# Moving row statistics, rounding and clipping of an attention and feed-forward pipeline from VectorE to ScalarE and GpSimd, with the loop written out

## The edit

The first half's loop is written out: all 20 steps are straight code. On x1, mean and variance (batch statistics on VectorE) become a sum and a sum of squares on ScalarE with four small GpSimd operations for the deviation, and the normalised rows xb are made by ScalarE. The subtraction of the rounding constant, which ends each rounding, goes from VectorE to ScalarE for the two inputs qg, qu and for the intermediate qi. Clipping of the intermediate and its product with the smoothing row go from VectorE to GpSimd, at the start of its step. The query rows are no longer normalised: GpSimd scales the query weights by the reciprocal deviation, TensorE multiplies the mean column by these weights, and ScalarE turns that into the bias of the query copy. The buffers xn2 (once shared with xsu) and qx are handled accordingly.

```diff
-def steps(eng, tiles, lag, step):
-    lead = lag + 2
-    for i in range(lead):
-        step(i, i % 2, i // 2)
-    with eng.Fori(lead // 2, tiles // 2 - 1) as turn:
-        for parity in range(2):
-            step(turn * 2 + parity, parity, turn)
-    for i in range(tiles - 2, tiles + lag):
+def steps(tiles, lag, step):
+    for i in range(tiles + lag):
         step(i, i % 2, i // 2)
...
-            prod, xsi, qi, xn2 = uact, gact, inter, xs[1]
+            prod, xsi, qi = uact, gact, inter
+            wqs, qbias = simp, small_a[:, 4:5]
...
-                def rstd(g, n, count):
-                    pool.wait_ge(S[f"var_{g}"], count)
-                    pool.tensor_tensor(stats[n][:, 15:16], stats[n][:, 14:15], half[:], ALU.pow) \
-                        .then_inc(S[f"rstd_{g}"], 1)
+                def query_weights(t):
+                    pool.wait_ge(S["var_c"], t + 1)
+                    pool.tensor_tensor(sc[:, 15:16], sc[:, 14:15], half[:], ALU.pow).then_inc(S["rstd_c"], 1)
+                    pool.wait_ge(S["rstd_c"], t + 1)
+                    pool.wait_ge(S["context_done"], min(t + 3, T))
+                    pool.tensor_scalar(wqs[:], wq[:], sc[:, 15:16], 1.0, ALU.mult, ALU.mult).then_inc(S["wqs_ready"], 1)
+                def mean_b(t):
+                    pool.wait_ge(S["b_sum"], t + 1)
+                    pool.tensor_tensor(sb_[:, 1:2], sb_[:, 0:1], neg_inv[:], ALU.mult).then_inc(S["b_mean"], 1)
+                def deviation_b(t):
+                    pool.wait_ge(S["b_square"], t + 1)
+                    pool.tensor_tensor(sb_[:, 3:4], sb_[:, 2:3], pos_inv[:], ALU.mult).then_inc(S["b_order"], 1)
+                    pool.wait_ge(S["b_order"], 3 * t + 1)
+                    pool.tensor_tensor(sb_[:, 4:5], sb_[:, 3:4], epsc[:], ALU.add).then_inc(S["b_order"], 1)
+                    pool.wait_ge(S["b_order"], 3 * t + 2)
+                    pool.tensor_tensor(sb_[:, 5:6], sb_[:, 4:5], half[:], ALU.pow).then_inc(S["b_order"], 1)
+                    pool.wait_ge(S["b_order"], 3 * t + 3)
+                    pool.tensor_tensor(sb_[:, 6:7], sb_[:, 1:2], sb_[:, 5:6], ALU.mult).then_inc(S["b_ready"], 1)
...
+                    if DD:
+                        pool.wait_ge(S["silu_ready"], d + 1)
+                        if positive(d):
+                            pool.wait_ge(S["qiT_done"], d)
+                        pool.tensor_scalar(inter[:], sig[:], LIMIT, -LIMIT, ALU.min, ALU.max) \
+                            .then_inc(S["inter_ready"], 1)
+                        pool.wait_ge(S["inter_ready"], d + 1)
+                        pool.tensor_tensor(xsi[:], inter[:], ii[:], ALU.mult).then_inc(S["xsi_ready"], 1)
                     if B:
                         pool.wait_ge(S["xb_ready"], b + 1)
                         for n, inv in enumerate((ig, iu)):
                             if positive(b * 2 - 1 + n):
                                 pool.wait_ge(S["qx_ready"], b * 2 - 1 + n)
-                            if n and positive(d):
-                                pool.wait_ge(S["q_done"], d)
                             pool.tensor_tensor(xs[n][:], xb[:], inv[:], ALU.mult).then_inc(S["xs_ready"], 1)
                     if live(a + 1, T):
                         mean_a(a + 1)
                     if DD:
                         pool.wait_ge(S["y_read"], d + 1)
                         pool.tensor_tensor(x2[p][:], x2[p][:], x1[p][:], ALU.add).then_inc(S["x2_ready"], 1)
-                        rstd("c", 2, d + 1)
+                        query_weights(d)
...
-                        rstd("b", 1, a + 1)
+                        mean_b(a)
+                        deviation_b(a)
                     if DD:
                         if C:
...
                         pool.wait_ge(S["kz0_ready"], HEADS * (d + 1))
                         masks(KH, UP, "kz1_ready")
...
+                def sum_b(t, q):
+                    act.wait_ge(S["x1_ready"], t + 1)
+                    if positive(t):
+                        act.wait_ge(S["b_ready"], t)
+                        act.wait_ge(S["xs_ready"], 2 * t)
+                        act.wait_ge(S["xb_ready"], t)
+                    act.activation(xb[:], x1[q][:], ACT.Identity, accum_out=sb_[:, 0:1]).then_inc(S["b_sum"], 1)
+                def square_b(t, q):
+                    act.wait_ge(S["b_mean"], t + 1)
+                    act.wait_ge(S["b_sum"], t + 1)
+                    act.activation(xb[:], x1[q][:], ACT.Square, bias=sb_[:, 1:2], accum_out=sb_[:, 2:3]) \
+                        .then_inc(S["b_square"], 1)
+                def normalise_b(t, q):
+                    act.wait_ge(S["b_ready"], t + 1)
+                    act.wait_ge(S["b_square"], t + 1)
+                    act.activation(xb[:], x1[q][:], ACT.Identity, bias=sb_[:, 6:7], scale=sb_[:, 5:6]) \
+                        .then_inc(S["xb_ready"], 1)
                 def step(i, p, turn):
                     (a, b, d, c, e), (A, B, DD, C, E) = tiles_of(i)
                     if isinstance(i, int) and i == 0:
                         sum_a(0, 0, 1)
                         square_a(0, 0)
                         normalise_a(0, 0)
+                    if B:
+                        normalise_b(b, 1 - p)
...
+                        if DD and s == 1:
+                            act.wait_ge(S["xsi_rounded"], d + 1)
+                            act.activation(qi[:], xsi[:], ACT.Identity, bias=unroundc[:]).then_inc(S["qi_ready"], 1)
...
+                                act.wait_ge(S["xs_rounded"], 2 * b + n + 1)
+                                if positive(2 * b - 1 + n):
+                                    act.wait_ge(S["qT_done"], 2 * b - 1 + n)
+                                act.activation(qx[n][:], xs[n][:], ACT.Identity, bias=unroundc[:]) \
+                                    .then_inc(S["qx_ready"], 1)
...
+                        if A and s == 7:
+                            sum_b(a, p)
                         if DD and s == 7:
                             act.wait_ge(S["q_done"], d + 1)
+                            if positive(d):
+                                act.wait_ge(S["q_copied"], d)
+                            act.activation(qbias, sbank[:, 0, QC:QC + 1], ACT.Identity, bias=bqc[:],
+                                           scale=-HD ** -0.5).then_inc(S["qbias_ready"], 1)
+                            act.wait_ge(S["qbias_ready"], d + 1)
                             if C:
                                 act.wait_ge(S["s_done"], (c + 1) * NB)
-                            act.activation(qsb[:], big1[:], ACT.Identity, bias=bqc[:], scale=HD ** -0.5) \
+                            act.activation(qsb[:], big1[:], ACT.Identity, bias=qbias, scale=HD ** -0.5) \
                                 .then_inc(S["q_copied"], 1)
+                        if A and s == 7:
+                            square_b(a, p)
                         if s == 7 and live(a + 1, T):
                             normalise_a(a + 1, 1 - p)
...
-                    if B:
-                        dve.wait_ge(S["rstd_b"], b + 1)
-                        if positive(2 * b):
-                            dve.wait_ge(S["xs_ready"], 2 * b)
-                        normalise(xb[:], x1[1 - p][:], 1).then_inc(S["xb_ready"], 1)
...
-                            dve.wait_ge(S["silu_ready"], d + 1)
-                            dve.tensor_scalar(inter[:], sig[:], LIMIT, -LIMIT, ALU.min, ALU.max) \
-                                .then_inc(S["inter_ready"], 1)
-                            dve.wait_ge(S["inter_ready"], d + 1)
-                            dve.tensor_tensor(xsi[:], inter[:], ii[:], ALU.mult).then_inc(od.sem, od.up())
-                            dve.wait_ge(od.sem, od.count())
+                            dve.wait_ge(S["xsi_ready"], d + 1)
                             dve.tensor_reduce(small_b[:, 8:9], xsi[:], AX.X, ALU.max,
...
-                        if DD and s == 1:
-                            dve.wait_ge(S["xsi_rounded"], d + 1)
-                            if positive(d):
-                                dve.wait_ge(S["qiT_done"], d)
-                            dve.tensor_scalar(qi[:], xsi[:], ROUND, None, ALU.subtract).then_inc(S["qi_ready"], 1)
...
-                        if B and s in (3, 4):
-                            n = s - 3
-                            dve.wait_ge(S["xs_rounded"], 2 * b + n + 1)
-                            if positive(2 * b - 1 + n):
-                                dve.wait_ge(S["qT_done"], 2 * b - 1 + n)
-                            dve.tensor_scalar(qx[n][:], xs[n][:], ROUND, None, ALU.subtract) \
-                                .then_inc(S["qx_ready"], 1)
...
-                        if DD and s == 6:
-                            dve.wait_ge(S["rstd_c"], d + 1)
-                            if positive(d):
-                                dve.wait_ge(S["q_done"], d)
-                            normalise(xn2[:], x2[p][:], 2).then_inc(S["xn2_ready"], 1)
```

(49 more changed lines are left out.)

## What the kernel has to compute

```python
x = x + tanh(g_xattn[0]) * L0_xattn(ctx, ctx, layernorm(x))      # tiles of 128 rows x 1024: x1
x = x + tanh(g_ffn[0]) * L0_ffn(layernorm(x))                    # x2
x = x + tanh(g_xattn[1]) * L1_xattn(layernorm(x), ctx)           # x3
x = x + tanh(g_ffn[1]) * L1_ffn(layernorm(x))                    # second half of the kernel

def L0_ffn(x):                        # quantised: row scale, round, clip, product with integer weights
    x = x.astype(bfloat16)
    qg, sg = dynamic_quant(x, inv_gate); qu, su = dynamic_quant(x, inv_up)
    inter = clip(silu(quant_gemm(qg, sg, ...)) * quant_gemm(qu, su, ...), -10, 10).astype(bfloat16)
    qi, si = dynamic_quant(inter, inv_inter)
    return quant_gemm(qi, si, w_down, s_wdown)

def dynamic_quant(x, inv_smooth):
    xs = x * inv_smooth
    scale = max(max(abs(xs), axis=-1) / 127, 1e-8)
    return clip(round(xs / scale), -127, 127), scale

def L1_xattn(x, cond, ...):           # 8 heads of 16 channels, a window of 16 positions
    q = Wq @ x + bq; k = Wk @ cond + bk; v = Wv @ cond + bv
    return Wo @ (softmax over the window of q.k / 4, times v) + bo
```

## Baseline

| what | before |
|---|---|
| median of 3 runs | 1652.43 us (1650.27 to 1655.01) |
| the profiled execution: time | 1647.64 us |
| its span | 1645.8 us |
| mean granted TensorE clock | 0.947 |
| TensorE busy, whole span | 1471.2 us (89%) |
| VectorE busy | 842.4 us (51%) |
| ScalarE busy | 482.8 us (29%) |
| GpSimd busy | 454.5 us (28%) |
| TensorE busy from 180 to 260 us (steps written out) | 74.17 of 80 us |
| VectorE busy there | 76.68 of 80 us |
| TensorE busy from 340 to 420 us (in the loop) | 70.03 of 80 us |
| VectorE busy there | 70.81 of 80 us |

### One profiled run, no edit

How to read it: one execution, slowest core, us unless ns; L and a number is a source line. 1 busy time by engine, 2 the same in 40 slices (tenths; PEclk the granted TensorE clock), 3 DMA queues, 4 the chain that set the end, 5 groups by cost and what they waited for, 6 DMA issues and landing times.

```text
span 1645.8 us, 33574 instructions
## 1 busy us (share of the span) xinstructions
PE 1471.2 (89%) x13348; PEld 922.5 (56%) x13458; DVE 842.4 (51%) x1782; ACT 482.8 (29%) x719; POOL 454.5 (28%) x538
## 2 busy tenths in 40 slices
PE   6568999898989998746999999999999999999995
PEld 3334555454545554324667666676676766666763
DVE  1368999898989998754553132131231311311202
ACT  1344455444544443212550211202212112121110
POOL 1156655555556666500221000000000000000100
PEclk9789999899999999967999999999999999999998
DMA  9322333333333322234651101011010020110101
GB/s 354 115 95 78 99 99 105 92 94 92 97 90 97 103 63 56 59 116 145 204 188 39 40 0 66 11 38 38 0 51 25 0 76 0 38 38 1 52 1 38
DMA packets 94841, 123.13 MB, mean 75 GB/s; under 512 B 13328, under 2 KB 71696, under 8 KB 94736
## 3 DMA queue, kind: packets, MB, share of 16 engines
q1 hardware_dynamic: 86672, 99.76, 19.5%
q10 hardware_dynamic: 8064, 21.85, 3.5%
HBM read 84.86 MB, written 18.87 MB: 63 GB/s over the span
## 4 chain that ended last, share of the span: by engine, by line
PE 51%; DVE 1%; issue 1%; ACT 1%; DMA 0%; POOLq 0%; POOL 0%; DVEq 0%; SPq 0%
PE ub L1358 25%; PE yb L1375 24%; PE xbank L1318 1%; PE lb L1338 1%; DVE xT L1194 0%; ACT hT L1137 0%; DVE st L1162 0%; ACT hf L1133 0%; ACT rl L1129 0%; PE lb L1347 0%; DMA x_tiles<-x_scratch 0%; DMA inv_up_or_beta<-in_up_w 0%; DVE hT L1234 0%; POOLq L922 0%; DVE x3o L1179 0%
## 5 line engine op out<-in xcount | busy, mean ns | idle before, releaser
L1234 DVE TENSOR_TENSOR hT<-hf,hT 128x512 bf16<-128x512 f32 x80 | 59.8, 747 | 538.4 <-ACT hT L1137 538.4
L1358 PE MATMUL ub<-xT,up_hi 128*128 128x256 bf16 x2048 | 254.9, 273 | 0.0
L1375 PE MATMUL yb<-down_hi,hT 128*128 128x512 bf16 x961 | 242.0, 379 | 3.3
L1358 PEld LDWEIGHTS ub<-xT,up_hi 128*128 128x128 bf16 x2048 | 200.4, 98 | 36.8
L404 POOL TENSOR_SCALAR kz<-kp,headmask 128x528 f32<-128x528 f32 (+1 forms) x256 | 195.3, 783 | 0.0
L1129 ACT ACTIVATE rl<-ub 128x512 f32<-128x512 f32 x64 | 38.1, 595 | 451.5 <-PE ub L1358 451.5
L1375 PEld LDWEIGHTS yb<-down_hi,hT 128*128 128x128 bf16 x1024 | 99.0, 98 | 103.8
L914 PE MATMUL pvbank<-vbd,probsT 128*32 128x68 f32 x4096 | 96.9, 234 | 47.4 <-DVE pvn L621 38.7
L1358 PE MATMUL ub<-xT,up_lo 128*128 128x256 bf16 x1024 | 132.7, 273 | 0.0
L1375 PE MATMUL yb<-down_lo,hT 128*128 128x512 bf16 x512 | 131.4, 379 | 0.0
L914 PEld LDWEIGHTS pvbank<-vbd,probsT 128*32 128x32 f32 x4096 | 76.1, 112 | 81.7 <-issue 68.8
(11 more groups left out here) (201 smaller groups left out, 2297.5 us busy)
## 6 DMA issues: line engine op xcount, KB each, us to landing
vbd<-vt SPq DMA_DIRECT2D x512, 34.0 KB, 1.9
x_tiles<-x_scratch SPq DMA_DIRECT2D x32, 512.0 KB, 3.3
x_tiles<-in_x SPq DMA_DIRECT2D x16, 512.0 KB, 3.8
ctxa<-in_ctx SPq DMA_DIRECT2D x16, 512.0 KB, 4.8
ctxT<-in_ctxT SPq DMA_DIRECT2D x16, 512.0 KB, 4.4
ctxc<-in_ctx SPq DMA_DIRECT2D x16, 512.0 KB, 3.6
x_scratch<-x3o ACTq DMA_DIRECT2D x16, 512.0 KB, 2.8
out<-x_tiles ACTq DMA_DIRECT2D x16, 512.0 KB, 2.6
```

What stands on the lines that cost most here:

```text
L1234: dve.tensor_tensor(hT[s][:, 1, :], hf[:], hT[s][:, 0, :], ALU.subtract).then_inc(S["hid_lo"], 1)
L1358: ins = pe.matmul(ub[:, c % 2, W2 * b:W2 * b + W2], w[wa][:, k, c0 + P * b:c0 + P * b + P], xT[xa][:, k, :], start=(q == 0 and k == 0), st ...
L1375: ins = pe.matmul(yb[:, j, HALF * h:HALF * h + HALF], hT[c % 2][:, xa, W2 * b + P * j:W2 * b + P * j + P], w[wa][:, k0 + b, HALF * h:HALF ...
```

## Timing with the edit

New time over old: 1.0476, so slower.

The change made the kernel slower: 1730.41 us (median of 4 runs, 1726.9 to 1731.89) against 1651.35 us, a ratio of 1.0476 with a 95% interval of 1.0446 to 1.0505.

A forecast was written before the change was run, and what follows sets the result against it. The prediction took first-half TensorE and VectorE to run in lockstep, with VectorE waiting on a longer chain. +104 us for the chain and -22 us for loop ends gave +82, put as +75: 1727 us, range 1675 to 1760.

The forecast's parts named there:

- The chain's length: First half, step end: ScalarE and GpSimd work in sequence ends at 441.9, adding 7.4 us per step, about 14 steps, +104 us.
- The step of 36.0 us: First half before the change: a step without a loop end, 436.45 - 400.49, the base for the 7.4 us growth.
- The loop ends: First half: writing the loop out removes four pauses of 4.53 us plus about 1 us of slow matmuls each, -22 us.
- The rest of the change: First half: normalised query rows leave VectorE, but off the chain that sets the step; no size given.
- The way to the other side: First half: GpSimd chain hides, VectorE's eight microseconds less shorten steps by 2 us waits, near 1590 us; faster 0.15.

## Afterwards

### Why the prediction was right

The prediction was that the kernel gets slower, to 1727 us; it measured 1730.41 us.

**The main cause.** After the change VectorE, in every step, waits 6.8 us for the product of the clipped intermediate with its smoothing row, and TensorE behind it 7.07 us. That product now stands in GpSimd's queue behind 5.4 us of key masks, and the masks behind the deviation of x1, which needs ScalarE's square pass, which stands behind the sum pass and the query copy. Shown by putting both parts back: with the statistics and normalised rows of x1 and with clip and multiply on VectorE again, and all else of the change kept, the kernel took 1622.65 us, 107.8 us less, and a step 36.2 instead of 44.4 us. The difference closes row by row: 5.35 us of TensorE's wait for VectorE (7.07 to 1.72), 1.03 us of its wait for the query copy (1.71 to 0.68), 2.0 us of slow matmuls behind the long wait, less 0.22 us of a new small wait: 8.16, against 44.36 - 36.25 = 8.11 us.

**The chain's length.** The prediction let the sum, the copy, the square, the deviation, the masks, clip and multiply follow one another, had the multiply end 13.5 us after the start of the sum and a step grow by 7.4 us. The profile after has the same order and needs 12.4 us for it (429.17 to 441.60; the masks take 5.37 us, not 6.5); the middle steps grew by 44.37 - 37.5 = 6.9 us against the kernel before with its loop written out. In the profiled executions the second half starts 94.5 us later than in that kernel (833.10 against 738.63), where +104 was forecast. Two omissions nearly cancel in this difference. The step of 36.0 us from which the prediction counted ran at a granted TensorE clock of 1.00, while the steps of 37.5 us ran at 0.95; and the slow matmuls, 1.6 us of a step of 37.5 us and 2.0 us of a step after, were left out on both sides.

**The loop ends.** Forecast as four of 5.5 us, -22 us. There are three between four turns, and they cost 6.6, 4.7 and 6.3 us; the kernel before with only its loop written out took 1637.5 us, 12.6 us less. This term was mis-sized. In its profiled execution the second half starts 16.0 us earlier (738.63 against 754.62), and then takes 4 us longer, though nothing in it was changed; no run shows why.

**The rest of the change.** The query rows' normalisation was put down as off the chain, and the roundings got no term at all. That was wrong in size: the kernel with both parts back differs from the loop alone only by the roundings on ScalarE and the query weights, and takes 1622.65 against 1637.5 us, 14.9 us less. Roundings and query weights were not run apart. In a step the gain is 37.5 - 36.25 = 1.25 us, and it goes with the granted clock, 0.95 against 1.00: two steps of the kernel before that ran at 1.00 (165 to 237 us) took 36.1 and 36.2 us with all this work still on VectorE. The two mis-sized terms nearly cancel, which is luck: -12.6 - 14.9 + 107.8 = +80.3 (measured 1730.41 - 1651.35 = 79.1; each difference is known to some 5 us), forecast -22 + 104 = +82, put as +75. By the start of the second half in the profiled executions the parts are -16.0 - 9.5 + 104.0 = +78.5 us. That the last of them meets the forecast +104 is luck as well: against the kernel with both parts back a step grew by 8.1 us, not 7.4.

**The way to the other side**, with a chance of 0.15, held that the chain on GpSimd hides and VectorE's eight microseconds less per step pay, for about 1590 us. VectorE was as full as TensorE before, and yet TensorE waited for it only some 2 us in a step: with the roundings and the query weights alone moved, VectorE's busy time fell by 20 of 300 us and this wait from 2.16 to 1.72 us. Between 300 and 600 us, before and after (busy of PE, PEld, DVE, ACT, POOL with counts, then clock, DMA share, GB/s):

```profile
300.00:600.00 300.00, 263.69 (x3278) 144.75 (x3291) 267.91 (x620) 135.73 (x210) 177.62 (x223) 0.93 0.31 93
```

```profile
300.00:600.00 300.00, 240.03 (x2946) 131.39 (x2946) 192.61 (x481) 164.93 (x249) 163.54 (x242) 0.92 0.28 83
```

VectorE's busy time fell by 75.3 us of 300, and TensorE's with it. The Trainium skill's page "Perfetto Trace Analysis", section "Identifying the Most-Contended Engine", says that the engine with the highest occupancy is the one to optimize first (TensorE it judges otherwise than by matmul busy time); here that is VectorE (267.91 us), and relieving it in a way that lengthens its wait cost 4.8%. What decided was the order in which the result came back to it. The Trainium skill's page "Perfetto Trace Analysis", section "Optimizing Scalar/DVE Operations", says that moving some work from a saturated VectorE to ScalarE, or even to GpSimd, may make sense, but that a move between VectorE and GpSimd might not help because they share a read port of the on-chip memory. The runs here agree with it for the roundings (a gain, with the query weights, of 14.9 us) and for clip and multiply (a loss of 55 to 58 us), but not for the statistics and normalised rows, which went mostly to ScalarE and cost 50 to 53 us. And what cost most was the place in the queue, not the engine: with clip and multiply kept on GpSimd but ahead of the deviation and the masks the kernel took 1682.5 us, with these two on VectorE 1675.6 us.

**Is it the load on ScalarE?** No: with only clip and multiply back on VectorE, ScalarE is as busy as after (582.8 against 583.7 us) and the time falls to 1675.6 us; with clip and multiply merely moved ahead in GpSimd's queue it falls to 1682.5 us. What ScalarE's passes cost is their place in the chain: the masks wait for the deviation and the deviation for the square pass, so that with clip and multiply on VectorE the moved statistics still cost 53 us (1675.6 against 1622.65). The sum pass also delays the query copy, by 1.0 us per step.

**One thing the prediction did not see.** It followed only VectorE's wait for the multiply; behind it stand others. With the masks moved behind clip, multiply and the smoothing products the kernel still took 1703.4 us, because TensorE then waits 3.2 us for the masks in most steps; with clip and multiply moved ahead VectorE waits 4.0 us for the smoothing products behind the masks. All the work that GpSimd has between the deviation and the next step's fourth part (masks 5.4, clip and multiply 1.8, two smoothing products 4.3 us) is wanted at once, so none of the orders that were run pays the late start back in full. No order with the masks ahead of the deviation was run.

### What to carry to other kernels

An engine that is busy 90% of the time is not yet the one to unload: follow what it waits for, and ask where in the helper's queue the moved operation will stand and what that queue waits for first. An idle helper (GpSimd was busy for 177.6 of 300 us before and 163.5 after) can still be late, when its work comes in one burst that all consumers want at the same moment. When a change has several parts, run them as a square: here two parts that cost 107.8 us hid two that gained 12.6 and 14.9 us.

### What the runs showed of the hardware

TensorE's pauses can cost more than their length. In the kernel before with its loop written out, the pause of 2.16 us is followed by slow matmuls:

```profile
462.42 0.72 PE L906 MATMUL pvbank<-vbd,probsT 128*32 128x68 f32 x32 [2.16 <-DVE pvn L613]
...
463.33 1.44 PE L765 MATMUL sbank<-kz,qsb 128*32 128x376 f32 x8
464.70 3.06 PE L804 MATMUL big<-ctxT,xnT 128*128 128x128 f32 x16
```

The last two rows take 0.84 and 2.05 us in the kernel after with the statistics, clip and multiply back on VectorE, where the pause was 1.72 us. Over 300 to 600 us, first the loop alone written out, then the kernel with the parts back (columns as above):

```profile
300.00:600.00 300.00, 279.36 (x3473) 153.34 (x3473) 280.93 (x656) 143.15 (x220) 186.75 (x232) 0.95 0.32 96
```

```profile
300.00:600.00 300.00, 276.40 (x3621) 152.68 (x3636) 260.51 (x645) 170.37 (x260) 193.44 (x251) 1.00 0.33 99
```

The granted clock is 0.95 in the first, a mean over both of its levels (1.2 and 2.4 GHz), and 1.00, the higher level throughout, in the second (0.92 after). The slow matmuls are 1.6 us per step, and the step is 1.3 us longer; the 0.4 us by which the pause is shorter is taken back by other waits (for the query copy 0.68 instead of 0.38 us, and a new one of 0.22 us).

The length of one pause does not decide it. The kernel before has two steps at a clock of 1.00 (from 165.18 and 201.30), behind pauses of 2.17 and 1.94 us, with no slow matmul and 36.1 and 36.2 us long; its next step, behind a pause of 1.92 us, has slow matmuls, a clock of 0.95 and 37.6 us. What makes the clock fall in the one and not in the other is not shown.

GpSimd and VectorE slow each other when they work side by side. The eight masks at a step's end took 6.48 us in the kernel before, with VectorE's passes among them, and 5.37 us after, while VectorE mostly stood waiting; in the kernel with the parts back they take 6.51 us again. The other way round, VectorE's multiply with the smoothing row took 0.69 us in the kernel before while GpSimd did nothing (at 316.39), 1.06 us beside the masks (433.42) and 2.53 us beside a smoothing product (395.92). The Trainium skill's page "SBUF — State Buffer", section "SBUF: two separate sides", says that the two engines share one pair of ports, and that a GpSimd operation or a VectorE operation that needs it, such as one with two inputs in that memory, holds it alone for the whole instruction; these lengths agree with it in direction, and no run here isolates the ports.
